# Attention scores of three blocks computed with keys standing and tokens moving

**Trace summary.** How to read it: one execution, slowest core, us unless ns; L and a number is a source line. 1 busy time by engine, 2 the same in 40 slices (tenths; PEclk the granted TensorE clock), 3 DMA queues, 4 the chain that set the end, 5 groups by cost and what they waited for, 6 DMA issues and landing times.

```text
span 172.5 us, 3252 instructions
## 1 busy us (share of the span) xinstructions
PE 165.3 (96%) x1089; PEld 111.0 (64%) x1089; DVE 118.0 (68%) x312; ACT 117.2 (68%) x250; POOL 93.2 (54%) x214
## 2 busy tenths in 40 slices
PE   6999899999999999999999999999999999999992
PEld 2897688787665484568656775578466645754481
DVE  1788988667976997498639954895759733754423
ACT  3487845985986776985788587859787158705530
POOL 2000548664369577556774485566655865624650
PEclk9999999999999999999999999999999999999999
DMA  5999999930020072106130604043400520332003
GB/s 172 352 321 315 406 408 413 414 142 1 0 70 25 0 124 81 71 4 122 30 125 0 120 2 154 4 64 62 152 4 13 109 122 0 66 59 122 0 4 122
DMA packets 21344, 20.59 MB, mean 119 GB/s; under 512 B 16080, under 2 KB 17360, under 8 KB 21328
## 3 DMA queue, kind: packets, MB, share of 16 engines
q1 hardware_dynamic: 21184, 20.32, 37.7%
q10 hardware_dynamic: 144, 0.07, 0.2%
HBM read 12.39 MB, written 4.19 MB: 96 GB/s over the span
## 4 chain that ended last, share of the span: by engine, by line
PE 70%; ACT 12%; DVE 10%; issue 3%; POOL 2%; DVEq 0%; POOLq 0%
PE gate_ps L965 20%; PE up_ps L965 19%; PE out_ps L978 16%; PE att_ps L890 4%; PE att_ps L928 3%; ACT hhi L368 3%; DVE h L715 3%; PE out_ps L890 3%; ACT silu L362 2%; POOL hlo L493 2%; ACT probs L316 2%; PE att_ps L1021 2%; DVE xs L671 2%; DVE y_sb L727 1%; ACT xn L343 1%
## 5 line engine op out<-in xcount | busy, mean ns | idle before, releaser
L493 POOL TENSOR_TENSOR hlo<-h,hhi 128x512 f16<-128x512 f32 (+1 forms) x54 | 59.7, 1109 | 47.1 <-ACT hhi L368 47.0
L715 DVE SCALAR_TENSOR_TENSOR h<-up_ps,silu 128x512 f32<-128x512 f32 (+1 forms) x54 | 33.8, 626 | 29.1 <-ACT silu L362 28.9
L368 ACT CAST hhi<-h 128x512 f16<-128x512 f32 (+1 forms) x54 | 30.6, 568 | 24.2 <-DVE h L715 24.2
L978 PE MATMUL out_ps<-wd_T,hhi 128*128 128x256 f16 x180 | 40.5, 273 | 0.8 <-POOL hlo L493 0.8
L362 ACT ACTIVATE silu<-gate_ps 128x512 f32<-128x512 f32 (+1 forms) x54 | 29.4, 544 | 16.6 <-PE up_ps L965 16.5
L978 PE MATMUL out_ps<-wd_T,hlo 128*128 128x256 f16 x180 | 40.5, 272 | 0.0
L965 PE MATMUL gate_ps<-xhi,wg_T 128*128 128x512 f16 (+1 forms) x108 | 29.7, 356 | 0.7 <-DVE scores L620 0.4
L965 PE MATMUL gate_ps<-xlo,wg_T 128*128 128x512 f16 (+1 forms) x108 | 29.7, 356 | 0.1
L965 PE MATMUL up_ps<-xlo,wu_T 128*128 128x512 f16 (+1 forms) x108 | 29.6, 355 | 0.0
L965 PE MATMUL up_ps<-xhi,wu_T 128*128 128x512 f16 (+1 forms) x108 | 29.6, 355 | 0.0
L978 PEld LDWEIGHTS out_ps<-wd_T,hhi 128*128 128x128 f16 x180 | 17.6, 98 | 5.2 <-POOL hlo L493 2.1
(11 more groups left out here) (145 smaller groups left out, 223.8 us busy)
## 6 DMA issues: line engine op xcount, KB each, us to landing
xs<-in_x SPq DMA_DIRECT2D x7, 512.0 KB, 11.7
xT<-in_x_T SPq DMA_DIRECT2D x7, 512.0 KB, 12.4
out_y<-y_sb SPq DMA_DIRECT2D x6, 512.0 KB, 2.6
wg_int<-in_w_gate SPq DMA_DIRECT2D x1, 768.0 KB, 16.4
wu_int<-in_w_up SPq DMA_DIRECT2D x1, 768.0 KB, 17.1
wd_int<-in_w_down SPq DMA_DIRECT2D x1, 768.0 KB, 17.8
xs<-in_x SPq DMA_DIRECT2D x2, 256.0 KB, 3.6
xT<-in_x_T SPq DMA_DIRECT2D x2, 256.0 KB, 4.3
```

The source lines that it names most:

```text
L368: nc.scalar.copy(hhi[:, c, 0:n], h32[:, c, 0:n]).then_inc(hhi_ready, 1)
L493: nc.gpsimd.tensor_tensor(hlo[:, c, 0:n], h32[:, c, 0:n], hhi[:, c, 0:n], ALU.subtract).then_inc(hlo_ready, 1)
L715: v.scalar_tensor_tensor(out=h32[:, c, 0:n], in0=up_ps[c % 2][:, 0:n], scalar=H_SCALE / (LN_SCALE * QUANT), in1=silu[:, c % 2, 0:n], op0=A ...
L978: last = mm(y_bank(k, j)[:, y_cols(k, j)], half[:, c, j * P:(j + 1) * P], wd_T[:, c], start=(c == 0 and n == 0 and first), stop=(c == HC - ...
```

**Timings so far.**

- median of 3 runs: 179.73 us (179.03 to 182.36)
- profiled execution, its own time: 174.33 us
- its span: 172.5 us
- TensorE matmul busy: 165.3 us (96%)
- VectorE / ScalarE / GpSimd busy: 118.0 / 117.2 / 93.2 us
- granted TensorE clock: 1.000
- chain that ended last, by engine: PE 70%, ACT 12%, DVE 10%
- the same chain from 60 to 122 us: PE lines alone (L978, L965, L890, L928)

**Computes.**

```python
x = x + tanh(g_xattn[0]) * xattn(layernorm(x), ctx, W, b)
x = x + tanh(g_ffn[0])   * ffn(layernorm(x), w_gate, w_up, w_down)

def xattn(ix, iother, W, b):              # ix (4,1024,256), iother (4,64,256)
    ex, eother = ix @ W.T + b, iother @ W.T + b
    align = softmax(einsum('bld,bmd->blm', ex, eother))     # 64 keys per token
    return einsum('blm,bmd->bld', align, iother)

def ffn(x, w_gate, w_up, w_down):         # int32 weights / 127, hidden size 768
    h = silu(x @ wg.T) * (x @ wu.T)
    return h @ wd.T
```

**Patch.** For blocks 6, 7 and 8 the 64 keys are the standing operand, and x moves, 256 columns (two tiles) in one matmul. Even tiles (g = 0) go to output partitions 0 to 63, odd tiles to 64 to 127, in the first half of `out_ps[1]`. This is issued after gate/up chunk 1. VectorE copies the result to `scores_T`. Where the scores were computed before, TensorE now transposes two 128x128 pieces back into `att_ps[0]`, in the layout that `row_max` reads. `TURNED_FROM` is 6 and `SCORED_EARLY` is 5, so the branches that need `TURNED_FROM <= a <= SCORED_EARLY` are never taken. The three float32 weight buffers, used only in the branch for wide weights, now share memory with the integer weights.

```diff
+            def copy_scores_T(a):                      # VectorE, between h_of(k, 1) and h_of(k, 2)
+                dve.wait_ge(sT_done, a - TURNED_FROM + 1)
+                if a > TURNED_FROM:
+                    dve.wait_ge(s_done, a)
+                v.tensor_copy(scores_T[:], out_ps[1][:, 0:BLOCK // 2]).then_inc(sT_copied, 1)
...
+            def score_turned(a):                       # TensorE
+                pe.wait_ge(xT_in[a], 16)
+                pe.wait_ge(out_free, FIRST[a - 3])
+                x_of = xT[:, FIRST[a] * D:FIRST[a + 1] * D].rearrange("p (t g c i) -> p t g c i", g=2, c=DC, i=P)
+                b = batch_of(a, 0)
+                for c in range(DC):
+                    for g in range(2):
+                        last = mm(out_ps[1][g * M:(g + 1) * M, 0:BLOCK // 2].rearrange("p (t i) -> p t i", i=P),
+                                  key_T[:, c, b * M:(b + 1) * M], x_of[:, :, g, c], start=(c == 0), stop=(c == DC - 1))
+                last.then_inc(sT_done, 1)
+
+            def turn_back(a):
+                bank, col = (out_ps[1], BLOCK // 2) if a <= SCORED_EARLY else (att_ps[0], 0)
+                pe.wait_ge(sT_copied, a - TURNED_FROM + 1)
+                for t in range(MAX_TILES // 2):
+                    last = nc.tensor.transpose(bank[:, col + t * P:col + (t + 1) * P], scores_T[:, t * P:(t + 1) * P], ident[:])
+                last.then_inc(s_done, 1)
...
+                if TURNED_FROM <= k + 3 < NB:          # after gate_up(k, 1)
+                    score_turned(k + 3)
...
                 gate_up(k, 4)
                 if next3 and k + 3 > SCORED_EARLY:
                     pe.wait_ge(x1_ready, FIRST[k + 2] // 2 + 1)
-                    score(k + 3)
+                    if k + 3 >= TURNED_FROM:
+                        turn_back(k + 3)
+                    else:
+                        score(k + 3)
```

More of the change, by code:

```diff
@@ L37 @@
 SCORED_EARLY = 5
+TURNED_FROM = 6
 SHARED_NORM = (2, 3)
@@ L124, in gated_cross_attention_and_ffn @@
         probs_F = sb("probs_F", [M, BLOCK], F32)
+        scores_T = sb("scores_T", [P, BLOCK // 2], F32)
         row_hi = sb("row_hi", [P, MAX_TILES * D], F16)
@@ L142, in gated_cross_attention_and_ffn @@
         wide_flag = sb("wide_flag", [1, 1], I32)
-        wgF_T = sb("wgF_T", [P, DC, HID], F32)
-        wuF_T = sb("wuF_T", [P, DC, HID], F32)
-        wdF_T = sb("wdF_T", [P, HC, D], F32)
+        wgF_T = wg_int[:].bitcast(F32).rearrange("p (c n) -> p c n", c=DC)
+        wuF_T = wu_int[:].bitcast(F32).rearrange("p (c n) -> p c n", c=DC)
+        wdF_T = wd_int[:].bitcast(F32).rearrange("p (c n) -> p c n", c=HC)
         gen_T = sb("gen_T", [P, D], F32)
@@ L178, in gated_cross_attention_and_ffn @@
         pv_done, pv_first, x1_first = sem("pv_done"), sem("pv_first"), sem("x1_first")
+        sT_done, sT_copied = sem("sT_done"), sem("sT_copied")
         x1_ready, xn2_ready = sem("x1_ready"), sem("xn2_ready")
@@ L617, in row_max @@
                 h, lo = soft_half(a), soft_at(a)
+                col = BLOCK // 2 if TURNED_FROM <= a <= SCORED_EARLY else 0
                 for j in range(n):
                     b = batch_of(a, j)
-                    last = v.scalar_tensor_tensor(out=scores[:, h, lo + j], in0=bank[:, j * M:(j + 1) * M],
+                    last = v.scalar_tensor_tensor(out=scores[:, h, lo + j], in0=bank[:, col + j * M:col + (j + 1) * M],
                                                   scalar=rsqrt[:, 0, at + j:at + j + 1], in1=b_dot[:, b * M:(b + 1) * M],
@@ L811, in _ @@
                     normalise_last(k + 1)
+                if TURNED_FROM <= k + 3 < NB:
+                    copy_scores_T(k + 3)
                 if k == LAST:
@@ L859, in _ @@
                 for w_int, w_F in ((wg_int, wgF_T), (wu_int, wuF_T), (wd_int, wdF_T)):
-                    v.tensor_scalar(w_F[:].rearrange(flat), w_int[:], 1.0 / QUANT, None, ALU.mult).then_inc(wf_ready, 1)
+                    v.tensor_scalar(w_F.rearrange(flat), w_int[:], 1.0 / QUANT, None, ALU.mult).then_inc(wf_ready, 1)
                 with dve.Fori(0, TILES) as t:
@@ L1091, in _ @@
                     pe.wait_ge(s_added, k + 3)
-                    score(k + 3, out_ps[1])
+                    if k + 3 < TURNED_FROM:
+                        score(k + 3, out_ps[1])
+                if TURNED_FROM <= k + 3 < NB:
+                    score_turned(k + 3)
                 if next2 and not late:
@@ L1101, in _ @@
                 gate_up(k, 3)
+                if TURNED_FROM <= k + 3 <= SCORED_EARLY:
+                    turn_back(k + 3)
                 if k in SPREAD:
```

**After the run.** Run time went up by 1.6%.

The changed kernel took 179.94 us in the median of six runs (176.30 to 185.06), the kernel before 179.06 us beside it. The medians hold runs that were disturbed, some by a lower granted clock; the comparison leaves these out, and by it the ratio is 1.0156, 95% interval 1.0103 to 1.0209: slower by about 1.6%. Whether it is more than 2% the interval leaves open. Timed once more, the changed kernel came to 1.0177 (1.0116 to 1.0238). The profiled execution took 176.30 us, with a span of 174.5 us against 172.5 us.

The account below looks back on a forecast made before the run. TensorE's matmuls were taken to bound the middle of the run; three blocks at 0.15 us less each gave about 0.4 us off 179.73, so 179.3 us, range 177.7 to 181.2.

Parts of the forecast that it names:

- The cost of the turned form on TensorE: Scores in the three changed blocks: 1.58 us per block on TensorE against 1.73 us, 0.15 us less, with partial overlap.
- A gain of up to 0.6 us per block: Last low half, before the last down products: only a gain over some 0.6 us per block would become a TensorE wait.
- the later attention matmuls push the chain of the low half back: Chain to the last low half through VectorE: later attention matmuls delay it too; no size given.
- VectorE's new copy of the turned scores: VectorE in the changed blocks: the added copy of about 0.4 us falls into idle time.
- The end of the run: Last stores after the blocks: the prediction names no term for them.
- The strongest way to a slower kernel: Turned matmuls: halves run one after the other, 2.03 us plus 0.2 us switching per block, about 181.2 us; no separate chance.

**Why the prediction was wrong.**

A time of 179.3 us, 0.4 us less than before, was forecast; the kernel became slower by a ratio of 1.0156 (1.0103 to 1.0209). That the median of 179.94 us still lies in the stated range of 177.7 to 181.2 us is luck: the range stood for the pace of the turned matmuls, and the time was lost elsewhere. The main cause is in two parts. The scores' matmuls were moved ahead of the chain that makes the last low half `hlo`, which the last eight down products of a block need, and TensorE then waited for it. From the start of block 3 to VectorE's last output operations that cost 0.9 us: 0.5 us in the three changed blocks (55.49 against 54.96 us) and 0.4 us behind them (48.46 against 48.07 us), where VectorE's first `h` in block 6, late behind the same last `h`, kept TensorE waiting. And the shorter TensorE program put its last load of instructions between the last four stores: 1.1 us in one profile of the changed kernel, 1.6 us in another. Together that is 2.0 to 2.5 us of the 172.5 us span, or 1.2 to 1.5%, inside the interval.

- *The cost of the turned form on TensorE was put at 1.58 us per block.* This term was mis-sized, on the safe side: it took five pass times of 0.217 us for the eight passes, 0.2 us for filling and emptying the array, which no run shows by itself, and 0.29 us for the transposes. The eight passes took 1.01 us, 0.14 us over four pass times, and lengthened the next chunk by 0.11 us (0.54 us for its first two matmuls in the chain instead of 0.43); the two transposes took 0.22 us. That makes 1.34 us, against 1.73 us for the old scores. Eight passes one after the other would, by an estimate from the pace measured before, have cost 1.74 us, so the two column halves did run side by side, and TensorE got 0.4 us per block free, not 0.15. The Trainium skill, "TensorEngine Tiling (Array Packing)", Tiling Modes, says that different tiles can load weights and multiply in parallel; the trace agrees, with 1.01 us for the eight passes.

- *A gain of up to 0.6 us per block was taken to fit before a wait shows.* This is the step that failed. The prediction said that the later attention matmuls push the chain of the low half back, but gave that no number and no place in its sum. The turned matmuls between gate/up chunks 1 and 2 delay chunk 3 by 1.1 us, and from chunk 3 on ScalarE, VectorE and GpSimd work in one chain to the last low half. Counted from the start of block 5 in the chain of waits, the low half was done after 16.8 us before (118.56 - 101.80) and after 17.4 us in the changed kernel (119.49 - 102.09), while TensorE came to it 0.4 us sooner. 0.5 us of slack became a wait of about 0.6 us. What stood behind chunk 4 before, the 1.73 us of scores, had not been in that chain at all: VectorE idled 0.22 us for the row split, the step ahead of the scoring, and then not for the scores. So moving time from there to ahead of chunk 3 lengthened that chain by 0.6 us and shortened only TensorE's own stream, by 0.4 us. With VectorE's last `h` taken ahead of the scoring, both waits went: the three blocks took 53.65 us, against 54.96 before and 55.49 with the change, and the stretch behind them 48.07 us again. The same order in the kernel before left the blocks at 54.88 us. Another place for the turned matmuls was not tried.

- *VectorE's new copy of the turned scores was to fall into idle time.* That held: it took 0.41 us, and VectorE still idled 1.48 us before its next `h`.

- *The end of the run was put at nothing, without a reason.* The change leaves the stores alone, and the prediction has no term for them. But TensorE has 18 matmuls fewer in the records, and its last 16 KB of instructions are loaded later, at 170.43 us instead of 166.36, in the middle of the last stores; the third store's issue took 1.57 us (2.09 and 2.11 in other profiles of the turned form), against 0.45 us. With 18 warming matmuls more at the start of the run, over the same columns in all, the load came 2.8 us ahead of the stores, every issue was short, and the end took 4.5 us again instead of 5.6 to 6.1; so it did when the last `h` was moved as well. The Trainium skill, "Runtime: NRT & Kernel Launch", Instruction fetch mechanics, says that instructions come in blocks of 16 KiB over a DMA queue of the engine's own and that crossing a block's boundary is mostly hidden. The trace agrees on the blocks: 9 packets with 0.15 MB in all on that queue. The load at 170.43 us cost TensorE nothing, as its last product had started at 169.81, but it cost the stores 1.1 to 1.6 us, and the measurement decides.

- *The strongest way to a slower kernel was taken to be the two column halves running one after the other, 181.2 us.* That did not come about: the eight passes took 1.01 us, not 1.74. The loss came by the two ways above.

**What to carry to other kernels.**

Before work is moved along an engine's stream, follow the chain of the other engines that starts between the old place and the new one: a move that shortens the stream can still lengthen the loop through the others, and a slack of 0.5 us is soon used up. Price the delay that the move gives to that chain as its own term, beside the saving. When a change alters how many instructions an engine has, look also at where its loads of instructions fall, above all beside the stores at the end.

**What was not expected of the hardware.**

Two float32 products in the two column halves cost together little more than one alone: the eight passes of 256 columns took 1.01 us, which is 0.14 us over four times 0.217 us, the pass time estimated from passes of 192 columns.

One load of 16 KB of instructions among the last stores held up the issue of one for 1.6 to 2.1 us. In all three profiles where that happened the load started 0.2 us behind the issue's start, and the issue ended 0.2 to 0.4 us behind the load. The load took 1.2 to 1.6 us there; with nothing else moving the last load took 0.96 us in two profiles and 1.3 to 1.5 us in three, so it is not shown that the stores lengthen it. From 171.2 to 172.3 us, until the delayed store's data came, the rate lay under 30 GB/s, where it had been above 300. Why the issue waits for the load, whether on one DMA engine's queue or elsewhere, no run here shows.
